# A node map in two columns, its source and target writes interleaved block by block

### What does this kernel compute?

```python
edge_index = jnp.stack([src, dst])
x = _layernorm(x + _L0_gnn_ref(x, ..., src, dst), axis=-1)            # attention over incoming edges
x = _layernorm(x + _L1_gnn_ref(x, W, src, dst, edge_weight), axis=-1) # out[src] += w * (x @ W.T)[dst]
x = _layernorm(x + _L2_gnn_ref(x, edge_index, ...), axis=-1)          # attention over incoming edges
x = _layernorm(x + _L3_gnn_ref(x, src, dst, edge_weight, W, b), axis=-1)  # out[dst] += w * x[src], then @ W.T + b
return x
```

### What was edited?

The map gets two columns, one for the slot as a source and one for the slot as a target, and is cleared to zero in the setup by two transfers of 400 KB. A source's slot goes to element 2n, a target's to element 2n + 1, so that neither replaces the other. After the four source writes of a block the four target writes of the same block are issued, on a semaphore of their own. A look-up reads both columns, and at the beginning of the stage of additions VectorE takes the target's slot where it is not zero, and the source's otherwise.

```diff
--- before.py
+++ after.py
@@ -97,7 +97,7 @@
           slot_src, slot_dst, dump_col, ident_in, upper_in, w_fc, lin_w, w1t, w3t, attn_l, attn_r, att,
           bias_row, ln_w, ln_b, b3, out):
     dram = lambda name, shape, dt=F32: nc.dram_tensor(name, shape, dt, kind="Internal").ap()
-    node_slot = dram("node_slot", [N, 1], I32)
+    node_slot = dram("node_slot", [2 * N, 1], I32)
     run_rows = dram("run_rows", [EP + 1, F])
     mid_rows = dram("mid_rows", [DUMP + GE, F])
     end_rows = dram("end_rows", [2 * EP + 1, F])
@@ -131,6 +131,9 @@
         slot_s = keep("slot_s", [P, T], I32)
         slot_d = keep("slot_d", [P, T], I32)
         slots = keep("slots", [P, T], I32)
+        found = keep("found", [P, T, 2], I32)
+        last2_idx = keep("last2_idx", [P, T], I32)
+        src2f = keep("src2f", [P, T])
         one_idx = keep("one_idx", [P, T], I32)
         only_src = keep("only_src", [P, T], I32)
         twin = keep("twin", [P, T])
@@ -183,6 +186,7 @@
         after = sb("after", [P, 1])
         mean = sb("mean", [P, 3])
         zeros = sb("zeros", [P, GE * F // P])
+        no_slots = sb("no_slots", [125, 2 * N // 250], I32)
         centred = sb("centred", [P, 4, F])
         ps_row = ctx.enter_context(nc.psum_tensor("ps_row", [1, P], F32))
         ps_col = ctx.enter_context(nc.psum_tensor("ps_col", [P, 1], F32))
@@ -218,6 +222,9 @@
                     sp.dma_start(dst, src).then_inc(loaded, 16)

                 sp.wait_ge(zeroed, 1)
+                table = m["node_slot"].rearrange("(p a) w -> p (a w)", p=125)
+                for half in range(2):
+                    sp.dma_start(table[:, half * (N // 125):(half + 1) * (N // 125)], no_slots[:, :]).then_inc(stored, 16)
                 sp.dma_start(m["mid_rows"][DUMP:DUMP + GE, :].rearrange("(p a) w -> p (a w)", p=P), zeros[:, :]).then_inc(stored, 16)
                 for table in (m["run_rows"], m["mid_rows"]):
                     sp.dma_start(table[0:1, :], zeros[0:1, 0:F]).then_inc(stored, 16)
@@ -236,7 +243,7 @@
                 sp.wait_ge(runs_out, 16)
                 sp.dma_start(run_tiles[:, :, :], m["run_lin"].rearrange("a (h i j) -> (a i) h j", h=2, j=P)).then_inc(runs_in, 16)
                 sp.wait_ge(pick_in, 16 * R)
-                sp.wait_ge(stored, 16 * 6)
+                sp.wait_ge(stored, 16 * 8)

             @block.scalar
             def _(act):
@@ -250,13 +257,15 @@
             @block.vector
             def _(v):
                 c = Steps(v, chain)
-                nc.vector.memset(zeros[:, :], 0.0).then_inc(zeroed, 1)
+                c.do(nc.vector.memset(no_slots[:, :], 0))
+                c.then(nc.vector.memset(zeros[:, :], 0.0))
+                v.sem_inc(zeroed, 1)
+                c.do(nc.vector.memset(m["found"][:, :, :], 0))
                 c.do(nc.vector.memset(m["pick"][:, :, :], 0.0))
                 c.do(nc.vector.memset(m["vec_cols"][:, :, :], 0.0))
                 c.do(nc.vector.memset(row[0:1, P:P + 1], NONE))
                 c.do(nc.vector.memset(low[:, :], LOW))
                 c.do(nc.vector.memset(m["ones_1"][:, :], 1.0))
-                c.do(nc.vector.memset(m["slots"][:, :], 0))
                 c.then(nc.vector.memset(one[:, :], 1.0))
                 nc.vector.memset(centred[:, 3, :], 1.0).then_inc(pick_clear, 1)
                 v.wait_ge(loaded, 16 * len(loads))
@@ -313,6 +322,8 @@
                 c.then(nc.vector.scalar_tensor_tensor(out=cand2[:, :], in0=eq[:, :], scalar=FAR, in1=m["dst_idx"][:, :],
                                                       op0=ALU.mult, op1=ALU.add))
                 c.do(nc.vector.tensor_copy(m["last_idx"][:, :], cand2[:, :]))
+                c.do(nc.vector.tensor_scalar(m["last2_idx"][:, :], cand2[:, :], 2.0, 1.0, ALU.mult, ALU.add))
+                c.do(nc.vector.tensor_scalar(m["src2f"][:, :], m["src_idx"][:, :], 2.0, None, ALU.mult))
                 c.do(nc.vector.tensor_copy(m["srcf"][:, :], m["src_idx"][:, :]))
                 c.do(nc.vector.tensor_copy(m["dstf"][:, :], m["dst_idx"][:, :]))
                 c.do(nc.vector.memset(m["one_col"][:, :], 1.0))
@@ -555,30 +566,31 @@
         later, behind = sb("later", [P, U, GE]), sb("behind", [P, GE])
         srcs_in = [sem(f"srcs_in{i}") for i in range(NW)]
         found, vec = sem("found"), sem("vec")
-        mapped, looked = m["gather_sems"].all[6:8]
+        mapped, looked, mapped_d = m["gather_sems"].all[6:8] + m["gather_sems"].all[44:45]
         steps = range(ND + 2)

         with nc.Block() as block:
             @block.gpsimd
             def _(pool):
-                bound = pool.to_reg(N - 1)
+                bound, map_bound = pool.to_reg(N - 1), pool.to_reg(2 * N - 1)
                 for t in range(T):
                     if t % U == 0:
                         pool.wait_ge(found, t // U + 1)
                         if t > 0:
                             pool.wait_ge(mapped, 16 * t)
                     nc.gpsimd.indirect_dma_start(
-                        m["node_slot"], bass.IndirectOffsetOnAxis(ap=m["one_idx"][:, t:t + 1], axis=0), m["slot_s"][:, t:t + 1],
-                        None, bounds_check=bound, oob_is_err=False).then_inc(mapped, 16)
+                        m["node_slot"], bass.IndirectOffsetOnAxis(ap=m["one_idx"][:, t:t + 1], axis=0),
+                        m["slot_s"][:, t:t + 1], None, bounds_check=map_bound, oob_is_err=False).then_inc(mapped, 16)
+                    if t % U == U - 1:
+                        for e in range(t - U + 1, t + 1):
+                            nc.gpsimd.indirect_dma_start(
+                                m["node_slot"], bass.IndirectOffsetOnAxis(ap=m["last2_idx"][:, e:e + 1], axis=0),
+                                m["slot_d"][:, e:e + 1], None, bounds_check=map_bound, oob_is_err=False).then_inc(mapped_d, 16)
                 pool.wait_ge(mapped, 16 * T)
+                pool.wait_ge(mapped_d, 16 * T)
                 for t in range(T):
                     nc.gpsimd.indirect_dma_start(
-                        m["node_slot"], bass.IndirectOffsetOnAxis(ap=m["last_idx"][:, t:t + 1], axis=0), m["slot_d"][:, t:t + 1],
-                        None, bounds_check=bound, oob_is_err=False).then_inc(mapped, 16)
-                pool.wait_ge(mapped, 32 * T)
-                for t in range(T):
-                    nc.gpsimd.indirect_dma_start(
-                        m["slots"][:, t:t + 1], None, m["node_slot"],
+                        m["found"][:, t, :], None, m["node_slot"].rearrange("(n w) o -> n (w o)", w=2),
                         bass.IndirectOffsetOnAxis(ap=m["src_idx"][:, t:t + 1], axis=0),
                         bounds_check=bound, oob_is_err=False).then_inc(looked, 16)
                 pool.wait_ge(looked, 16 * T)
@@ -645,7 +657,7 @@
                                                             op0=ALU.is_equal, op1=ALU.mult, accum_out=m["twin"][:, t:t + 1]))
                     c.wait()
                     nc.vector.scalar_tensor_tensor(out=m["one_idx"][:, k * U:(k + 1) * U], in0=m["twin"][:, k * U:(k + 1) * U],
-                                                   scalar=FAR, in1=m["srcf"][:, k * U:(k + 1) * U], op0=ALU.mult, op1=ALU.add
+                                                   scalar=2.0 * FAR, in1=m["src2f"][:, k * U:(k + 1) * U], op0=ALU.mult, op1=ALU.add
                                                    ).then_inc(found, 1)

                 def pairs(s, first, last):
@@ -1197,8 +1209,10 @@
             @block.vector
             def _(v):
                 c = Steps(v, ch)
-                c.do(nc.vector.tensor_copy(m["slotf"][:, :], m["slots"][:, :]))
-                c.wait()
+                c.then(nc.vector.scalar_tensor_tensor(out=m["slotf"][:, :], in0=m["found"][:, :, 1], scalar=0.0,
+                                                      in1=m["found"][:, :, 0], op0=ALU.is_equal, op1=ALU.mult))
+                c.then(nc.vector.tensor_tensor(m["slotf"][:, :], m["slotf"][:, :], m["found"][:, :, 1], ALU.add))
+                c.then(nc.vector.tensor_copy(m["slots"][:, :], m["slotf"][:, :]))
                 c.then(nc.vector.tensor_tensor(isd[:, :], m["slots"][:, :], m["slot_s"][:, :], ALU.not_equal))
                 c.then(nc.vector.tensor_scalar(isd[:, :], isd[:, :], FAR, None, ALU.mult))
                 c.then(nc.vector.tensor_tensor(isd[:, :], isd[:, :], m["srcf"][:, :], ALU.add))
```

### Where does the old version spend its time?

The page is one execution under the profiler, slowest core; times in us unless marked ns, Lnnn a source line. Parts: engine busy times, 40 slices in busy tenths (PEclk is TensorE's granted clock), DMA queues, the critical chain, the costliest instruction groups (busy, mean ns, idle before and its releaser), DMA issues. The chain is left out here.

```text
span 4620.6 us, 54098 instructions
## 1 busy us (share of the span) xinstructions
PE 3555.2 (77%) x15602; PEld 2482.4 (54%) x15602; DVE 3491.3 (76%) x9201; ACT 2142.7 (46%) x4280; POOL 3234.3 (70%) x3604
## 2 busy tenths in 40 slices
PE   4888999996888888857777737777777777558875
PEld 3656777774565555535454425454554545346553
DVE  6999999995888888862212128999999999769885
ACT  1222333333666666642222226777777777622222
POOL 2444677756888888838888866777777777367776
PEclk9899999998989999979988867777777777779998
DMA  4555676553444444435555533333333333145553
GB/s 136 217 207 208 220 238 237 227 212 129 151 149 155 152 152 151 150 108 105 103 102 102 100 72 91 107 105 104 109 100 113 99 109 107 64 145 180 166 160 120
DMA packets 335987, 653.76 MB, mean 141 GB/s; under 512 B 61242, under 2 KB 241255, under 8 KB 323148
## 3 DMA queue, kind: packets, MB, share of 16 engines
q1 hardware_dynamic: 211084, 429.70, 27.4%
q0 software_dynamic: 122304, 220.50, 19.2%
q10 hardware_dynamic: 2304, 0.11, 0.0%
HBM read 351.95 MB, written 309.21 MB: 143 GB/s over the span
## 5 line engine op out<-in xcount | busy, mean ns | idle before, releaser
L879 PE MATMUL ps_sum<-msg,same 128*128 128x264 f32 x1960 | 575.2, 449 | 101.4 <-DVE y_g L899 55.1
L879 PEld LDWEIGHTS ps_sum<-msg,same 128*128 128x128 f32 x1960 | 419.6, 224 | 245.4 <-DVE y_g L899 102.3
L1228 DVE COPY adds_add<-ps_add_add 128x1024 f32<-128x1024 f32 x49 | 60.0, 1225 | 507.2 <-PE ps_add_add L1255 492.1
L433 PEld LDWEIGHTS ps_dots_d<-vec_cols,turns_d 128*128 128x128 f32 x3136 | 377.2, 192 | 114.1 <-issue 59.8
L456 PE MATMUL ps_rank_d<-pick,coefT_d 128*128 128x512 f32 x784 | 422.7, 625 | 1.8 <-DVE x_d L472 1.1
L424 ACT ACTIVATE turns_d<-ps_turn_d 128x512 f32<-128x512 f32 x392 | 231.0, 595 | 405.1 <-PE ps_turn_d L414 398.9
L1245 PE MATMUL ps_sum_add<-equal_add,mrow_add 128*128 128x256 f32 (+3 forms) x784 | 282.6, 524 | 161.0 <-ACT mrow_add L1179 161.0
L570 POOL DMA_INDIRECT node_slot<-slot_s,one_idx x196 | 193.5, 987 | 286.3 <-DMA node_slot<-slot_s,one_idx 145.1
L433 PE MATMUL ps_dots_d<-vec_cols,turns_d 128*128 128x64 f32 x3136 | 379.1, 274 | 8.6 <-ACT turns_d L424 8.1
L808 PE MATMUL ps_probs<-ident,probs 8*128 8x8 f32 x784 | 141.8, 304 | 289.5 <-ACT probs L801 289.5
L1144 POOL DMA_INDIRECT mid_rows<-adds_add,aidx_add x196 | 310.0, 1582 | 72.0 <-issue 58.9
(11 more groups left out here) (257 smaller groups left out, 9642.5 us busy)
## 6 DMA issues: line engine op xcount, KB each, us to landing
x_d<-x_dram SPq DMA_DIRECT2D x49, 2048.0 KB
out_dram<-x_d SPq DMA_DIRECT2D x49, 2048.0 KB
ends<-dst_rows_dram SPq DMA_DIRECT2D x98, 256.0 KB, 4.7
run_rows<-kept_g SPq DMA_DIRECT2D x49, 512.0 KB, 3.1
mid_rows<-kept_g SPq DMA_DIRECT2D x49, 512.0 KB, 4.5
mid_rows<-own_g SPq DMA_DIRECT2D x49, 512.0 KB, 5.9
end_rows<-lifted_g SPq DMA_DIRECT2D x49, 512.0 KB, 3.5
end_rows<-y_g SPq DMA_DIRECT2D x49, 512.0 KB
```

The costliest lines, as they stand in the source:

```text
L433: t = self.nc.tensor.matmul(self.ps_dots[k % 2][:, 3 * j:3 * j + DOTS], self.turns[q % 2][:, c, u * P:(u + 1) * P], self.m["vec_cols"][:, ...
L879: t = self.nc.tensor.matmul(self.ps_sum[j % 2][:, 0:H * HW], self.same[r % 2][:, tri(u, j):tri(u, j + 1)], self.msg[:, u, :, :].rearrange( ...
```

### How long did it take before?

| | before |
|---|---|
| time, median of 3 runs | 4619.88 us (4615.81 to 4628.22) |
| the profiled execution | 4622.39 us, span 4620.6 us |
| busy: PE, DVE, ACT, POOL | 3555.2 us (77%), 3491.3 us (76%), 2142.7 us (46%), 3234.3 us (70%) |
| DMA moved | 653.76 MB, mean 141 GB/s |
| source writes L570, target writes L575, look-ups L580 (POOL) | 193.5, 190.5, 195.4 us busy |

### What was predicted before the run?

The prediction took VectorE up to about 480 us, then TensorE, to bound the dense stage, not GpSimd. About 175 us saved off the path counted nothing; 4619.9 + 1 gave about 4621 us, range 4611 to 4633 us.

### What happened to the run time?

The edit hardly moved the run time (-0.28%).

The changed kernel takes 4606.94 us (4600.84 to 4612.34, 10 runs) against 4619.62 us (4608.12 to 4630.78, 10 runs) of the kernel before: a ratio of 0.9972, 95% interval 0.9961 to 0.9983. It is faster by some 12.7 us. Two later sets of runs gave 0.9974 (0.9961 to 0.9987) and 0.9978 (0.9966 to 0.9990).

A forecast was written before the change was run, and what follows sets the result against it.

The forecast's parts named there:

- the speed-up of GpSimd: Dense stage: target writes move into gaps of the source writes, saving about 175 us on GpSimd, none on the path.
- the dense tiles end the stage: Dense stage: it ends with the dense tiles, some 50 us after the map; nothing before the barrier waits for look-ups.
- the map was expected at 830 to 840 us: GpSimd, dense stage: 49 blocks take about 510 us from 65 us, plus 255 us of look-ups; 1010 us before.
- 10.4 us per block of writes: GpSimd, dense stage: a block becomes eight issues of about 1.3 us each.
- TensorE to set the pace after 480 us by itself: Dense stage: VectorE paces up to about 480 us, then TensorE, busy 216.51 of 220 and 229.06 of 230 us.
- the whole sum for the change was 1 us: Setup: a few short VectorE operations and two table clears add 1 us; two more operations hide under the additions' first gathers.
- a slower kernel, 4641 us: Before 480 us: target writes raise DMA share from 0.55 towards 0.70, late tiles cost VectorE some 5%; chance slower 0.08.
- a freer TensorE: Dense stage: TensorE runs freer without GpSimd's traffic at its end, a few microseconds; chance of a faster kernel 0.08.

### Why was the prediction wrong, and where it was right?

**The main cause.** The targets are sorted, so the 128 writes of 4 bytes of one target transfer fall on nodes close together in the map: 4 nodes apart on average (25,000 edges, 100,000 nodes), 16 bytes in the kernel before and 32 after the change. In the kernel before, these writes delay the tile loads beside them, and TensorE, which sets the pace there, runs dry. The change gives a node 8 bytes instead of 4, and TensorE's waits end. Fourteen tiles of the dense stage, most of which are processed while the kernel before issues its target writes, took 256.7, 263.1, 265.0 and 258.4 us in the four profiles with 4 bytes per node and sorted transfers (the kernel before twice, once with only its memory layout moved, once with only the table cleared), mean 260.8 us. In the seven profiles with 8 bytes per node, or with the targets of one transfer dealt out far apart, they took 250.6 to 251.6 us, mean 251.1 us. In the four, TensorE's matmuls wait 4.4 to 8.3 us for tile loads between 480 and 760 us; in the seven they do not wait for one at all. The difference is 9.7 us, 0.21% of 4620 us, or a ratio of 0.9979. That lies inside the intervals of all seven ratios measured with the short tiles (0.9971 to 0.9987), those of the changed kernel (0.9972, 0.9974 and 0.9978, or 10 to 13 us) among them.

**What shows it.** Three kernels without the new order and without the second column have the 14 tiles short: one column at 8 bytes (251.5 us, ratio 0.9984, 0.9970 to 0.9998), the same with the table cleared (251.6 us, 0.9980), and the old table of 4 bytes with only the targets dealt out so that one transfer's writes lie far apart (250.8 us, 0.9987, 0.9971 to 1.0002). The last is the sharpest: apart from a few operations on the indices in the setup, it changes only which targets share a transfer. The interval of its whole time still reaches 1; its 14 tiles are what decides.

**Right: the speed-up of GpSimd is worth nothing.** The prediction said that interleaving shortens GpSimd's chain, that the dense tiles end the stage, and that none of it reaches the end. The last look-up was issued at 865.57 us in place of 1009.09 us, and the idle time before the next stage grew from 53.30 to 194.30 us. With the interleaving alone undone the kernel kept its gain, a ratio of 0.9971 (0.9957 to 0.9984). The size was off: the map was expected at 830 to 840 us, from 10.4 us per block of writes, but the blocks took 10.9 us each, and the look-ups began at 606.6 us and not near 575 us.

**The step that failed.** The prediction took TensorE to set the pace after 480 us by itself, busy 216.51 of 220 us, so that nothing GpSimd sends there lies on the path; the whole sum for the change was 1 us. The 3.49 us missing in that stretch were passed over beside a bound of 98%. They go with waits for tile loads (4.4 us between 480 and 760 us), and a late tile costs more than its wait: after one of 1.80 us a pair of matmuls took 1.91 us in place of 1.02 us. The granted clock was 0.73 between 520 and 525 us, and 0.55 between 523 and 526 us, near the lower of its two levels (1.2 GHz); the engine had stood idle just before. In the four profiles with long tiles 4.4 to 8.3 us of waits go with 14 tiles that are 5.6 to 13.9 us longer than the mean of the short ones. A second line was at hand and was read the wrong way. The DMA engines' share was 0.70 during the target writes and 0.55 before them. The prediction used it to price a slower kernel, 4641 us, in case the change brought those writes into another stretch. A part of the rise is more data (226 against 209 GB/s), but after the change the same stretch moved 240 GB/s at a share of 0.64. That the writes were already costing time where they stood, and that the change also altered where they land, was not asked. The prediction counted transfers (196 of each kind, before and after) and their issue time of about 1 us, and neither shows what a transfer does to others. It did name a freer TensorE as the way to a faster kernel, but from less traffic of GpSimd at the end of TensorE's part of the stage, as a few microseconds, and with a chance of 0.08.

**What the Trainium skill would have suggested.** In the Trainium skill, the page "DMA: Bandwidth & Descriptors", section "Specifications", says that a transfer below 512 bytes makes the DMA engine read, modify and write. No run here shows that mechanism by itself, and by it alone all the kernels here would be alike, since every write is 4 bytes. What the runs show is that the distance between 4-byte writes of one transfer decides: at the same 4 bytes per write the 14 tiles took 256.7 to 265.0 us with the targets sorted, and 250.8 us with them dealt out.

**What stays open.** Why close writes hold up the tile loads was not tried and stays open; neither was a table with other than 4 or 8 bytes per node tried, nor sorted writes at 4 bytes per node in the interleaved order. The first attention stage, 13.0 us shorter in the first pair of profiles, is no evidence: it took 976.5, 979.9 and 986.9 us in three profiles of the changed kernel, 989.5 and 986.5 us in two of the kernel before, and 990.8 us in the changed kernel with the old order, which had the whole gain. Over all profiles it took 986.5 to 989.6 us in the four with long tiles and 976.5 to 992.0 us in the seven others. A small part of the gain may lie there; the runs do not settle it.

### What carries over to other kernels?

When an engine is busy 98% of a stretch, look at which waits make up the missing 2%, because a change elsewhere may remove them. Scattered small writes should be judged by where the writes of one transfer land, not only by how many transfers there are: sorted indices put them close together, and dealing them out differently cost nothing that showed here. Before a stage is given the credit for a gain, profile the unchanged kernel a second time.

### What was not expected of the hardware?

Identical code moved by several microseconds at two places: in the first attention stage, as told above, and at the start of the dense stage. The first dense tile came out at 95.9 and 108.2 us in two profiles of the kernel before, and at 101.3, 94.0 and 97.9 us in three of the changed one. In the first pair the PE timeline shows why. The kernel before, 16 small matmuls at a time:

```profile
63.16 3.62 PE L433 MATMUL ps_dots_d<-vec_cols,turns_d 128*128 128x64 f32 x16
...
68.32 2.00 PE L433 MATMUL ps_dots_d<-vec_cols,turns_d 128*128 128x64 f32 x16
...
71.45 2.00 PE L433 MATMUL ps_dots_d<-vec_cols,turns_d 128*128 128x64 f32 x16 [0.25 <-ACT turns_d L424]
```

and the changed kernel:

```profile
62.97 3.62 PE L444 MATMUL ps_dots_d<-vec_cols,turns_d 128*128 128x64 f32 x16
...
68.13 3.67 PE L444 MATMUL ps_dots_d<-vec_cols,turns_d 128*128 128x64 f32 x16
...
78.55 3.67 PE L444 MATMUL ps_dots_d<-vec_cols,turns_d 128*128 128x64 f32 x16 [0.69 <-ACT turns_d L435]
...
84.78 3.67 PE L444 MATMUL ps_dots_d<-vec_cols,turns_d 128*128 128x64 f32 x16
...
89.99 2.00 PE L444 MATMUL ps_dots_d<-vec_cols,turns_d 128*128 128x64 f32 x16
```

A group of 16 takes about 3.6 us at first and 2.00 us later, and the drop came at 68 us in one execution and only at 90 us in the other, with the same instructions on TensorE. The granted clock in the windows of both reads 1.00 all through 60 to 88 us, so that view does not show the step; the durations do, and they stand nearly as the two levels of the clock, 1.2 and 2.4 GHz. That the clock is the cause is read from these durations alone. Before the step TensorE had in both been working since 60 us, after some 10 us without work.
